# Cache attention of the last batch by four heads and 256 queries, and its last layer in two parts

## The diff under test

The 40 steps of batch 1 are re-cut: a step scores four heads of a slot for 256 queries (four matmuls of 256 columns instead of two of 512), with the same 128x1024 exponential. `PARTS` gives the order of slot and half, so that the first 256 queries of every slot are done after 30 of the 40 steps. The end of layer 4 and layer 5 of batch 1 are then done in two parts of 256 tokens with semaphores of their own; the first part stands in the side stream of the 40 steps, after layer 5 of batch 0. In the second part the sine's argument is taken from PSUM by VectorE instead of ScalarE, and in the first both reads of the hidden tile are VectorE's. The output store is in three parts. All tables of `ORDER` from the rise on are replaced.

```diff
+        NT = NC + 1
+        PARTS = ((0, 0), (0, 1), (1, 0), (1, 1), (2, 0), (3, 0), (2, 1), (3, 1))
...
+        def part(i):
+            s, h = PARTS[i // NT]
+            return SL + s, i % NT, h
...
+            def query_scores(j, k, h):
...
+                for g in range(G):
+                    mm = pe.matmul(t.wide[0:nk, g // 2, (g % 2) * S // 2:(g % 2 + 1) * S // 2], keys_of(j, k, g),
+                                   qst[:, b, s, columns(h)], start=True, stop=True)
...
+                    if b == 1 and i % 2 and i > 1:
+                        values(*part(i - 3), (i - 3) // NT)
+                        values(*part(i - 2), (i - 2) // NT)
...
-                    side = itertools.chain(end(l, 0), begin(l + 1, 0))
+                    side = itertools.chain(end(4, 0), begin(5, 0), end(4, 1, 0), begin(5, 1, 0))
...
-            merge(ORDER[eng, "close"], itertools.chain(end(*UNITS[-1]), begin(5, 1)), side)
+            merge(ORDER[eng, "close"], itertools.chain(end(4, 1, 1), begin(5, 1, 1)), side)
...
     ("act", 4, 1): (
-        0, 0, 0, 0, 0, 0, 0, 0, 0, 0, 1, 0, 0, 1, 0, 1, 1, 0, 0, 1, 0, 2, 0, 1, 0, 0, 0, 0, 1, 0, 0, 0, 0,
-        0, 0, 0, 0, 0, 0, 3, 1),
+        0, 0, 0, 1, 0, 0, 0, 2, 1, 0, 0, 0, 0, 0, 4, 2, 0, 0, 0, 3, 1, 0, 3, 4, 0, 0, 0, 0, 0, 0, 0, 0, 5,
+        0, 3, 0, 1, 0, 1, 0, 1),
```

More of the change, by code:

```diff
@@ L262, in decoder @@
         presets = sem("presets")
[L263 to L265 removed]
+        stats_ready = [sem(f"stats_ready{q}") for q in range(B + 1)]
+        rstd_ready = [sem(f"rstd_ready{q}") for q in range(B + 1)]
+        xn_ready = [sem(f"xn_ready{q}") for q in range(B + 1)]
         res_ready = sem("res_ready")
[L267 removed]
+        bias_ready = [sem(f"bias_ready{q}") for q in range(B + 1)]
         max_ready = [sem(f"max_ready{b}") for b in range(B)]
@@ L276, in decoder @@
         mx_ready = sem("mx_ready")
+        turns_ready = sem("turns_ready")
         p_used = sem("p_used")
@@ L296, in decoder @@
         sinv_ready = sem("sinv_ready")
-        wrap_ready = sem("wrap_ready")
+        wrap_ready = [sem(f"wrap_ready{q}") for q in range(B + 1)]
         hi16_ready = sem("hi16_ready")
@@ L301, in decoder, with residual_there @@
         ones_ready = sem("ones_ready")
-        sine_ready = sem("sine_ready")
-        mix_ready = sem("mix_ready")
-        act_ready = sem("act_ready")
+        sine_ready = [sem(f"sine_ready{q}") for q in range(B + 1)]
+        mix_ready = [sem(f"mix_ready{q}") for q in range(B + 1)]
+        act_ready = [sem(f"act_ready{q}") for q in range(B + 1)]
         block = stack.enter_context(nc.Block())
-        quads_used = []
-        def residual_there(eng, l, b):
+        p_read = []
+        def residual_there(eng, l, b, h=None):
             if l == 0:
@@ L354, in decoder, with ahead @@
         MAX_PACE = 2.5
[L356 to L362, removed]
+        def ahead(i):
+            every = [(j, c, g) for j in range(LEADING["e"], B * SL) for c, g in max_list("e", j)]
+            return every[int(MAX_PACE * i):int(MAX_PACE * (i + 1))]
+        NT = NC + 1
+        PARTS = ((0, 0), (0, 1), (1, 0), (1, 1), (2, 0), (3, 0), (2, 1), (3, 1))
+        SHIFT_AT = {8: 1, 18: 2, 28: 3, 38: 4, 48: 5, 58: 6, 63: 7}
         HIDDEN_FIRST = 2
@@ L395, in weave @@
                     side = itertools.chain(end(l - 1, 1), begin(l, 1))
+                elif l == 3:
+                    side = itertools.chain(end(3, 0), begin(4, 0))
                 else:
-                    side = itertools.chain(end(l, 0), begin(l + 1, 0))
+                    side = itertools.chain(end(4, 0), begin(5, 0), end(4, 1, 0), begin(5, 1, 0))
                 merge(ORDER[eng, l, b], bulk(l, b), side)
@@ L401, in weave, with columns, blocks, chunks @@
                         pass
-            merge(ORDER[eng, "close"], itertools.chain(end(*UNITS[-1]), begin(5, 1)), side)
+            merge(ORDER[eng, "close"], itertools.chain(end(4, 1, 1), begin(5, 1, 1)), side)
             for _ in side:
                 pass
[L406 to L412, removed]
+        def columns(h):
+            return slice(0, S) if h is None else slice(h * S // 2, (h + 1) * S // 2)
+        def blocks(h):
+            return slice(0, NC) if h is None else slice(h * NC // 2, (h + 1) * NC // 2)
+        def chunks(h):
+            return range(NC)[blocks(h)]
+        def halved(key, h):
+            return key if h is None else key + (h,)
+        def part(i):
+            s, h = PARTS[i // NT]
+            return SL + s, i % NT, h
         def slot_of(j, g):
@@ L444, in _, with norm_T @@
             ring = [None, None]
-            def norm_T(l, b):
+            def norm_T(l, b, h):
                 if l == 0 and b == 0:
                     pe.wait_ge(par_in[0], 16)
[L449 to L452, removed]
+                q, count = stream(l, b, h)
+                t = claim(pe, halved(("xT", l, b), h), ring[b])
+                for n, c in enumerate(chunks(h)):
+                    pe.wait_ge(xn_ready[q], NC * count + n + 1)
+                    mm = pe.transpose(t.ap[:, n * 128:(n + 1) * 128], xn[:, b, c, :], ident)
                 mm.then_inc(t.filled, 1)
@@ L530, in max_tile, with keys_of, head_scores, values @@
                     pe.matmul(t.ap, q, kw[:, j % KR, g], start=True, stop=True).then_inc(t.filled, 1)
-            def score_tile(tag, j, k, nk, past, gp):
+            def keys_of(j, k, g):
                 b, s = j // SL, j % SL
-                t = claim(pe, ("sc", tag, j, k, gp), (0, 1))
+                if k == NC:
+                    return kbd[:, b, s, g * KC:(g + 1) * KC]
+                return kw[:, j % KR, g, k * 128:(k + 1) * 128]
+            def head_scores(j, k, gp):
+                b, s = j // SL, j % SL
+                t = claim(pe, ("sc", "e", j, k, gp), (0, 1))
+                nk = key_tiles("e")[k][1]
                 for i in range(2):
-                    g = 2 * gp + i
-                    keys = kbd[:, b, s, g * KC:(g + 1) * KC] if past else kw[:, j % KR, g, k * 128:(k + 1) * 128]
-                    mm = pe.matmul(t.wide[0:nk, i], keys, qst[:, b, s], start=True, stop=True)
+                    mm = pe.matmul(t.wide[0:nk, i], keys_of(j, k, 2 * gp + i), qst[:, b, s], start=True, stop=True)
                 mm.then_inc(t.filled, 1)
-            p_taken, early = [0], [0]
-            def values(tag, j, k, nk, first, last):
+            def query_scores(j, k, h):
                 b, s = j // SL, j % SL
-                if first:
-                    claim(pe, ("ov", tag, j), (5,))
-                    if s == 0:
+                t = claim(pe, ("sc", "e", j, k, h), (0, 1))
+                nk = key_tiles("e")[k][1]
+                for g in range(G):
+                    mm = pe.matmul(t.wide[0:nk, g // 2, (g % 2) * S // 2:(g % 2 + 1) * S // 2], keys_of(j, k, g),
+                                   qst[:, b, s, columns(h)], start=True, stop=True)
+                mm.then_inc(t.filled, 1)
+            early = [0]
+            def values(j, k, h=None, unit=0):
+                b, s = j // SL, j % SL
+                key = ("ov", "e", j) if h is None else ("ov", "e", SL + unit // 2)
+                nk = key_tiles("e")[k][1]
+                if k == 0 and unit % 2 == 0:
+                    claim(pe, key, (5,))
+                    if s == 0 and not h:
                         ready(("v", 4, b))
@@ L552, in values @@
                         pe.wait_ge(ones_ready, b + 1)
-                t = tiles[("ov", tag, j)]
-                p_taken[0] += 2
-                ready(("sc", tag, j, k, 1))
+                t = tiles[key]
+                ready(("sc", "e", j, k, 1 if h is None else h))
+                taken = len(p_read)
                 for g in range(G):
[L557 to L560, removed]
+                    if h is None:
+                        e = big[0:nk, 2 * ((taken + g // 2) % 8) + g % 2]
+                    else:
+                        e = big[0:nk, 2 * (taken % 8) + g // 2, (g % 2) * S // 2:(g % 2 + 1) * S // 2]
+                    mm = pe.matmul(t.ap[32 * g:32 * g + 32] if h is None else t.ap[32 * g:32 * g + 32, columns(unit % 2)],
+                                   window(vst[0:nk, b, k], 4 * g + s), e, start=(k == 0), stop=(k == NC))
+                if k == NC and (h is None or unit % 2):
                     mm.then_inc(t.filled, 1)
-                    quads_used.append((t.filled, t.nth))
+                    used = (t.filled, t.nth)
                 else:
@@ L565, in values @@
                     early[0] += 1
-                    quads_used.append((p_used, early[0]))
+                    used = (p_used, early[0])
+                p_read.extend([used] * (2 if h is None else 1))
             def heads(b):
[L569 to L586, removed]
                 if b == 0:
@@ L590, in heads @@
                     yield
-                yield from cached_heads(b, half)
-                if b == B - 1:
```

(162 more changed lines are left out.)

175 lines of the change are left out of this document (91 added, 84 removed), and 32 rows, old and new, of the table ORDER.

## The program it belongs to

```python
# layer 4: cross attention over [past | new] keys
scores = einsum('bhqd,bhkd->bhqk', qh, kh) / sqrt(hd)
scores = where(key_valid, scores, -1e30)
out = einsum('bhqk,bhkd->bhqd', softmax(scores), vh)      # 16 heads, hd = 8
x = x + out.transpose(0, 2, 1, 3).reshape(B, T, C) @ wo.T + bo
# layer 5: feed-forward
hidden = layernorm(x) @ W1 + b1                            # 128 -> 512
imag = w_imag * sin(theta + hidden * 0.1)
phase = cos(theta) * w_real + sin(theta) * w_imag
x = x + relu(hidden + phase * imag * 0.1) @ W2 + b2
```

## The kernel as it stood

| what | value |
|---|---|
| median of three runs | 450.32 us (448.19 to 452.16) |
| profiled execution, its own time | 451.48 us |
| its span | 449.6 us |
| PE, DVE, ACT busy over the span | 86%, 64%, 53% |
| 380 to 390 us: PE, DVE, ACT busy | 9.87, 8.99, 5.10 us of 10 |
| 400 to 405 us: PE, DVE, ACT busy | 4.93, 0.42, 4.97 us of 5 |
| 410 to 415 us: PE, DVE, ACT busy | 5.00, 4.36, 4.20 us of 5 |
| 425 to 430 us: PE, DVE, ACT busy | 0.66, 3.43, 2.01 us of 5 |
| granted TensorE clock, 410 to 415 and 430 to 435 us | 1.00 and 0.50 |

### Its profile

One profiled execution on the slowest core, in us unless ns is written; L12 is line 12 of the kernel. 1 busy time (PEld: TensorE's weight loads), 2 busy tenths in 40 slices (PEclk: granted clock), 3 DMA queues, 4 the chain that ended last, 5 costly groups with the idle time before them and its releaser, 6 DMA issues.

```text
span 449.6 us, 7342 instructions
## 1 busy us (share of the span) xinstructions
PE 386.7 (86%) x2796; PEld 207.8 (46%) x2796; DVE 287.1 (64%) x684; ACT 237.6 (53%) x360; POOL 42.0 (9%) x51
## 2 busy tenths in 40 slices
PE   2958878698999899979987888779999999999666
PEld 2544634343678567856664345323323233422335
DVE  4442644663247655497569477898689999815745
ACT  2513463347332425274855642656675666698745
POOL 4921002100001100010002000110000000100020
PEclk9995996869999999999998999999999999999969
DMA  7800000000000000120100000000000000000001
GB/s 241 339 0 16 2 0 0 0 1 0 2 1 0 14 1 1 45 87 2 37 15 2 15 23 15 0 1 2 23 1 12 13 1 1 0 1 1 2 0 47
DMA packets 9127, 10.85 MB, mean 24 GB/s; under 512 B 3819, under 2 KB 8069, under 8 KB 8709
## 3 DMA queue, kind: packets, MB, share of 16 engines
q1 hardware_dynamic: 9093, 10.39, 7.1%
HBM read 7.45 MB, written 0.52 MB: 18 GB/s over the span
## 4 chain that ended last, share of the span: by engine, by line
PE 66%; DVE 17%; ACT 9%; issue 4%; DMA 1%; POOL 1%; SPq 0%; DVEq 0%; ACTq 0%; POOLq 0%
PE one L558 7%; PE one L786 6%; PE pair L539 6%; DVE Mn L1026 5%; PE one L457 4%; PE one L530 4%; PE pair L800 3%; PE one L800 3%; PE one L462 2%; PE one L856 2%; PE one L473 2%; PE one L528 2%; PE one L452 2%; PE pair L462 2%; PE pair L601 2%
## 5 line engine op out<-in xcount | busy, mean ns | idle before, releaser
L1436 ACT ACTIVATE big<-pair 128x1024 f32<-128x1024 f32 (+1 forms) x80 | 79.4, 1023 | 35.6 <-PE pair L539 35.0
L1026 DVE TENSOR_REDUCE Mn<-one 128x1 f32<-128x512 f32 x128 | 80.6, 681 | 11.5 <-PE one L530 11.3
L530 PE MATMUL one<-kw,qst 128*128 128x512 f16 x128 | 42.7, 383 | 7.4 <-DVE Mn L1026 6.5
L558 PE MATMUL one<-big,vst 128*32 128x512 f32 (+1 forms) x320 | 42.6, 605 | 1.4 <-ACT PT L1419 1.3
L539 PE MATMUL pair<-qst,kw 128*128 128x512 f16 x128 | 37.5, 380 | 0.7 <-DVE qst L1038 0.6
L786 PEld LDWEIGHTS one<-params,big 128*128 128x128 f32 x256 | 30.8, 192 | 3.6 <-issue 2.9
L1634 ACT ACTIVATE big<-big 128x512 f32<-128x512 f32 x32 | 19.9, 630 | 22.3 <-DVE big L1318 22.3
L786 PE MATMUL one<-params,big 128*128 128x128 f32 x256 | 31.0, 275 | 0.0
L1675 POOL TENSOR_SCALAR veps<-mv 128x4 f32<-128x4 f32 x12 | 3.2, 263 | 271.2 <-DVE mv L979 271.2
L530 PEld LDWEIGHTS one<-kw,qst 128*128 128x128 f16 x128 | 12.3, 97 | 34.9 <-DVE Mn L1026 21.1
L1318 DVE TENSOR_TENSOR big<-one,params 128x512 f32<-128x512 f32 x32 | 21.5, 683 | 10.4 <-PE one L839 10.1
(11 more groups left out here) (296 smaller groups left out, 771.1 us busy)
## 6 DMA issues: line engine op xcount, KB each, us to landing
kw<-kst SPq DMA_DIRECT2D x64, 32.0 KB, 1.9
params<-par_dram SPq DMA_DIRECT2D x1, 1408.0 KB, 13.8
params<-par_dram SPq DMA_DIRECT2D x1, 1116.0 KB, 9.2
params<-par_dram SPq DMA_DIRECT2D x1, 1024.0 KB, 11.0
params<-par_dram SPq DMA_DIRECT2D x1, 904.0 KB, 4.6
halves<-half_dram SPq DMA_DIRECT2D x1, 800.0 KB, 7.8
params<-par_dram SPq DMA_DIRECT2D x1, 526.0 KB, 14.4
X<-x_dram SPq DMA_DIRECT2D x2, 256.0 KB, 3.0
```

Source lines behind the costliest of these rows:

```text
L530: pe.matmul(t.ap, q, kw[:, j % KR, g], start=True, stop=True).then_inc(t.filled, 1)
L558: mm = pe.matmul(t.ap[32 * g:32 * g + 32], window(vst[0:nk, b, k], 4 * g + s), big[0:nk, 2 * buf + g % 2], start=first, stop=last)
L1026: v.tensor_reduce(dst, src, AX.X, ALU.max).then_inc(t.drained, 1)
L1436: a.activation(big[0:nk, 2 * buf:2 * buf + 2], t.wide[0:nk], ACT.Exp, scale=SCALE).then_inc(t.drained, 1)
```

## A guess before measuring

TensorE and ScalarE were taken to share the limit until the last exponential, then a serial chain of waits to the end. The sum was 449.6 - 9.5 (tail) + 7 (saturated stretch), near 447 us, between 438 and 455.

## Timing with the edit

Change in run time: +4.3%.

The kernel became slower: 469.35 us (median of four runs, 464.25 to 470.11) against 449.54 us for the kernel before (four runs); the ratio is 1.0434, with a 95% interval of 1.0372 to 1.0495. The profiled execution has a span of 468.3 us against 449.6 us. Executions of one kernel fall into a fast and a slow state; ratios here compare the fast ones alone, and medians are over all.

What follows compares the result with a forecast made beforehand.

Steps and rivals of the forecast that it cites:

- Together about +7 us, partly overlapping: In the saturated stretch of exponentials: batch 0's sines and TensorE's extra work together add about 7 us, partly overlapping.
- the first half's projection: In the saturated stretch: batch 1's first-half transposes and projection join TensorE's queue, about 2 us.
- The sines with their table loads: Batch 0's four sines and two table loads among ScalarE's exponentials: about 5 us, where ScalarE had 3 us of slack.
- Batch 0's W2 product: In the saturated stretch: batch 0's last feed-forward product joins TensorE's queue, 2.05 us.
- Matmuls of half the columns cost perhaps 2 us more.: On TensorE in the saturated stretch: twice as many matmuls of half the columns cost perhaps 2 us more.
- A tail of 21.5 us.: After the last exponential: halving the series of projection and feed-forward cuts the tail from 31.1 to 21.5 us, 9.5 less.
- The way to the other side: Exponentials wait behind sines, TensorE's extra work adds: stretch grows 13 us, time about 454 us; slower by over 1%: 0.26.

## Looking back

### Why the prediction was wrong

The forecast was 447 us: a tail 9.5 us shorter, less about 7 us that the 40 steps of batch 1 would lose. The time was 469.35 us against 449.54 us. In the profiled executions the 40 steps lost 17.4 us, the tail gained 2.2 us, and 3.5 us came ahead of both, where the granted clock was lower in this execution (0.57 against 0.74 from 80 to 100 us). Against the forecast's sum these are 10.4, 7.3 and 3.5 us too much.

**The main cause.** To make room for batch 1's first half, the change moved batch 0's layer 5, on which nothing depends until the end, into the 40 attention steps, and on VectorE's in-order program it stands there ahead of what the attention waits for. With the attention re-cut but batch 0 left in its place the kernel took 450.74 us (ratio 0.9991); with the whole order of batch 0 moved and batch 1's last layer left in one piece it took 468.9 us, the time of the change. Between these two, the norm alone made it 455.13 us, and norm, hidden products and wraps 463.29 us. Each of these medians carries some 3 to 6 us of uncertainty, so the shares are read from the traces (us; a step has one exponential, and its start counts; the last is step 39):

| what of batch 0 stands early | median | step 4 to 16 | 16 to 24 | 24 to 39 | step 39 to the end |
|---|---|---|---|---|---|
| nothing, attention re-cut | 450.74 | 22.5 | 9.4 | 18.3 | 31.5 |
| norm, hidden products, wraps | 463.29 | 29.9 | 15.4 | 16.7 | 31.3 |
| the whole order of the change | 468.9 | 29.9 | 14.7 | 19.3 | 34.1 |
| the same, batch 1 in two parts (the change) | 469.35 | 31.4 | 15.6 | 20.5 | 29.9 |

Up to step 16, the residual, statistics and norm stand ahead of the last row maxima, where VectorE already limited (9.3 of 10 us busy): the last maximum ends 4.7 us later. Then the four hidden (W1) products of batch 0, 3.65 us in one block, stand ahead of step 16's scores on TensorE. From step 16 to 24, ten microseconds of VectorE, which add the bias to the hidden tiles and bring the sine's argument into one turn (the wraps), stand ahead of the shift of queries (a slot's row maxima enter its queries). The scores of the third slot of four heads wait for this shift. Its input was ready at 404.5 us, VectorE came to it at 409.30 us, and TensorE stood for 3.83 us.

**What the wait did to the clock.** Behind that wait TensorE ran at the lower of its two levels. In the changed kernel the granted clock was 1.00 (2.4 GHz) from 402 to 405 us, TensorE then stood from 405.95 to 409.78 us, and from 409.8 to 415.4 us the clock was 0.50 (1.2 GHz): eight score matmuls took 1.89 us and sixteen value matmuls 1.87, against 0.98 and 1.00. With the attention re-cut and batch 0 in its place there is no such wait, and the clock is 1.00 from 384 to 425 us. As an estimate from these rows, 5.6 us at half clock lose 2.8 us; with the wait of 3.83 us that is 6.6 us, near the 6.2 us by which steps 16 to 24 grew.

**"Together about +7 us, partly overlapping" for the stretch.** This is the step that failed most: what the 40 steps would lose to sines on ScalarE and to the W2 product, the first half's projection and narrower matmuls on TensorE. Steps 4 to 39 grew from 50.1 to 67.5 us, by 17.4 us. I had asked what ScalarE and TensorE would carry more, and two of these terms were wrong in size. The sines with their table loads, put at about 5 us, cost little: they ran mostly while TensorE stood for the shift, and the next exponential starts 1.58 us after its scores begin, against 1.07 us in the run with the wraps but no sines early. Batch 0's W2 product, put at 2.05 us, took 3.57 us: the 2.05 us are the last half of batch 1's. What I left out was VectorE: idle for most of 400 to 410 us in the kernel before, it looked like free room. But the room lies behind the last maxima, and the new order puts work in front of them and in front of the shift.

**"Matmuls of half the columns cost perhaps 2 us more."** They cost nothing that can be measured: at full clock two steps of values take 1.00 us in both kernels and two of scores 0.97 us before and 0.98 us after, and the re-cut alone left the time at a ratio of 0.9991.

**"A tail of 21.5 us."** This step failed too. From the end of the last exponential to the end of the kernel it took 28.9 us (31.1 before). The first half was meant to be ahead by ten steps. ScalarE had copied out its last attention tile at 428.4 us, but the tables put its next matmuls at 433.9 us, behind batch 0's W2 product (until 430.0 us) and some further steps of the attention, and its projection came at 437.17 us, just before the last step's scores (last exponential at 438.36 us). So its feed-forward layer ran wholly in the tail. VectorE's timeline of the kernel after:

```profile
447.24 0.48 DVE L1286 TENSOR_SCALAR PT<-pair,params 128x256 f32<-128x256 f32 x1
...
453.19 0.43 DVE L1301 SCALAR_TENSOR_TENSOR vtok<-kT,vtok 128x256 f32<-128x256 f32 x1
...
454.72 0.48 DVE L1307 SCALAR_TENSOR_TENSOR PT<-vtok,tv,PT 128x256 f32<-128x256 f32 x1
455.12 0.48 DVE L1290 TENSOR_SCALAR xn<-pair,tv 128x256 f32<-128x256 f32 x1
```

From 447.24 to 455.1 us VectorE works on the first half, and only then starts on the second half's turn. Leaving the first half's layer out took the tail from 28.9 to 24.3 us. The other 2.8 us over the forecast were not taken apart. A low clock is one part: in the change TensorE works only 4.92 of the 10 us from 450 us, the granted clock is 0.67 there and then 0.50, and the last twelve W2 matmuls take 2.94 us, where sixteen took 2.05 us before at 0.97:

```profile
440.00:450.00 10.00, 6.69 (x35) 4.49 (x32) 5.94 (x20) 3.45 (x6) 2.47 (x5) 1.00 0.00 1
450.00:460.00 10.00, 4.92 (x21) 3.88 (x20) 9.22 (x25) 5.17 (x13) 0.00 (x0) 0.67 0.00 0
460.00:468.00 8.00, 4.09 (x16) 3.50 (x16) 2.96 (x8) 2.22 (x6) 0.00 (x0) 0.50 0.12 33
```

(Busy us of PE, PEld, DVE, ACT and POOL in each window, then the granted clock, the DMA share and GB/s.) VectorE is 9.22 of 10 us busy in the second window: the tail changed its limit from a chain of engines to VectorE. Taking batch 0's sines, mixes and W2 product out of the tail did not shorten it either. With batch 1 in one piece it took 34.1 us from step 39 without them and 31.3 us with them. With batch 0's W2 product ahead of them, all 32 W2 matmuls of batch 1 took 4.05 us at a granted clock of 1.00; without it the last 24 took 5.49 us, and the clock was 0.50 from 460 to 464 us.

**The way to the other side.** I had named it, "the sines wait for VectorE's wraps ... while the exponentials stand behind them", priced it at 454 us and held it the less likely. Its direction was right, but its mechanism was hardly at work: the last sine starts at 409.42 us, right behind the last wrap (which ends at 409.38 us), and the run without early sines (463.29 us) shows that TensorE's wait for the shift behind the same wraps suffices. The price was too low because the norm ahead of the maxima, the shift and the clock behind the wait were missing from it.

**What stays open.** What the change would be worth with batch 0 left behind the steps and batch 1 still in two parts was not run, nor was the change with the shift put ahead of the wraps. The hidden products and the wraps were moved together, so their shares come from the trace and not from a run of each.

### What to carry to other kernels

When an order table pulls work into a saturated stretch, look on each in-order engine at what the pulled work stands in front of: an engine with idle time later may still be the one that everybody waits for now. A wait of TensorE can cost more than its length, as its clock may be lower behind it (here 3.83 us of standing and then 5.6 us at half clock). A stream cut in two gains only by the head start that its first half really gets in every engine's program. And idle time of an engine is room only behind the last result that others wait for.

### What the runs showed of the hardware

A switch of ScalarE's function table costs its load of 1.28 us and next to nothing beside it. In the changed kernel the load for the sines starts at 406.25 us and the first activation at 407.55; the load back at 410.06 us stands right behind the last sine (409.42 + 0.63), and the exponential follows at 411.36. The Trainium skill, in "ScalarE: Activation LUTs" (section "What ACT_TABLE_LOAD costs"), gives the load as about 1283 ns, which agrees, and a drain of about 1380 ns on top for every switch, which does not show here: from the last sine to the exponential it is 1.31 us.

Four stacked value matmuls of 32 columns of weights and 256 moving columns run in half the time of those with 512, at 1.00 us for sixteen against eight, although the batch needs twice as many weight loads for them (480 against 320 in the whole kernel, where one batch of two was re-cut).

TensorE's granted clock fell from 1.00 to 0.50 behind a wait of 3.83 us in the changed kernel (from 409.8 to 415.4 us), and behind the same wait in the kernel with norm, hidden products and wraps early (406 to 410 us). In the kernel before and in the one with the attention re-cut alone, which do not have this wait, it was 1.00 from 384 to 425 us.

The granted clock of one early window (80 to 100 us) differed between executions of nearly the same program: 0.57 in the changed kernel, where step 4 of the last attention starts at 370.9 us, 0.74 in the re-cut one with the new order ahead of the attention (366.8 us), and 0.91 in the changed one without the first half's layer 5 (365.0 us). Why is open.
